# Attention and projections of seven head pairs moved from 128-row matmuls to two 64-row tiles

**Profiler page.** How to read it: one execution, slowest core, us unless ns; L and a number is a source line. 1 busy time by engine, 2 the same in 40 slices (tenths; PEclk the granted TensorE clock), 3 DMA queues, 4 the chain that set the end, 5 groups by cost and what they waited for, 6 DMA issues and landing times.

```text
span 1269.4 us, 31193 instructions; the slowest of 8 cores (1261.8 to 1269.4 us)
## 1 busy us (share of the span) xinstructions
PE 1203.3 (95%) x12544; PEld 710.7 (56%) x12544; DVE 466.3 (37%) x933; ACT 668.3 (53%) x764; POOL 258.7 (20%) x320
## 2 busy tenths in 40 slices
PE   2788999999999999999999989999999999999997
PEld 1565675867758576675755544444444444444443
DVE  5874233342333333333246737512221221122112
ACT  4766888888888888888876631111211121112111
POOL 2022212132122221220015787401000100000001
PEclk9999999999999999999989989999999999999999
DMA  8764444546454444441032237731443144315401
GB/s 269 231 213 122 150 143 149 187 123 194 114 172 164 134 157 137 157 154 29 9 109 72 70 100 235 249 119 50 150 151 115 50 166 149 100 54 173 153 22 63
DMA packets 70813, 170.03 MB, mean 134 GB/s; under 512 B 24208, under 2 KB 24464, under 8 KB 70672
## 3 DMA queue, kind: packets, MB, share of 16 engines
q1 hardware_dynamic: 70672, 168.04, 41.1%
HBM read 136.55 MB, written 27.26 MB: 129 GB/s over the span
## 4 chain that ended last, share of the span: by engine, by line
PE 90%; DVE 4%; issue 2%; ACT 1%; DMA 1%; SPq 0%; DVEq 0%; POOL 0%; ACTq 0%; POOLq 0%
PE ps L732 26%; PE ps L561 14%; PE ps L754 12%; PE ps L605 11%; PE ps L636 11%; PE ps L551 9%; PE ps L646 4%; DVE bst_sb L839 1%; DMA xt<-x 1%; PE ps L717 1%; PE ps L531 1%; DVE rg L922 1%; PE ps L656 0%; ACT xn L775 0%; ACT pt L797 0%
## 5 line engine op out<-in xcount | busy, mean ns | idle before, releaser
L797 ACT ACTIVATE pt<-ps 128x1024 bf16<-128x1024 f32 x576 | 528.9, 974 | 112.8 <-PE ps L605 101.6
L732 PE MATMUL ps<-x2t,gu 128*128 128x512 bf16 x1536 | 336.8, 381 | 0.2 <-DVE x2t L954 0.2
L732 PEld LDWEIGHTS ps<-x2t,gu 128*128 128x128 bf16 x1536 | 150.3, 98 | 180.4 <-issue 3.6
L816 ACT ACTIVATE sil<-ps 128x512 bf16<-128x512 f32 x96 | 57.3, 597 | 294.3 <-PE ps L732 294.3
L636 PEld LDWEIGHTS ps<-vg,pt 128*128 128x128 bf16 x4352 | 168.9, 98 | 65.1 <-issue 34.2
L561 PE MATMUL ps<-xatt,wsl 128*128 128x512 bf16 x768 | 195.4, 384 | 4.8 <-DVE kt L862 3.8
L636 PE MATMUL ps<-vg,pt 128*128 128x65 bf16 x4352 | 186.2, 194 | 13.9 <-DVE on L926 9.6
L605 PE MATMUL ps<-qt,kt 64*128 64x256 bf16 (+1 forms) x2304 | 171.3, 267 | 5.0 <-ACT gates_sb L785 1.9
L1010 DVE TENSOR_TENSOR hT<-sil,ps 128x512 bf16<-128x512 bf16 x96 | 66.0, 688 | 253.4 <-ACT sil L816 253.4
L754 PE MATMUL ps<-wd,hT 128*128 128x512 bf16 x720 | 156.1, 379 | 0.0
L551 PE MATMUL ps<-wsl,xatt 128*128 128x128 bf16 x2048 | 133.8, 219 | 0.3 <-DVE vg L868 0.3
(11 more groups left out here) (56 smaller groups left out, 626.2 us busy)
## 6 DMA issues: line engine op xcount, KB each, us to landing
gu<-gub SPq DMA_DIRECT2D x96, 512.0 KB, 3.3
xt<-x SPq DMA_DIRECT2D x32, 512.0 KB, 6.5
stage<-wqkv SPq DMA_DIRECT2D x24, 512.0 KB, 5.1
stage<-wgate SPq DMA_DIRECT2D x24, 512.0 KB, 6.0
stage<-wup SPq DMA_DIRECT2D x24, 512.0 KB, 6.1
gub<-wbf SPq DMA_DIRECT2D x48, 256.0 KB, 5.9
stage<-wdown SPq DMA_DIRECT2D x24, 512.0 KB, 6.1
rowbuf<-x SPq DMA_DIRECT2D x16, 512.0 KB, 3.7
```

Of the source, the lines that this page charges most:

```text
L732: m = t.matmul(ps[:, 2 * (n % 2) + w, :], gu[:, n % 4, w, dc, :], x2t[:, c, dc, :], start=(dc == 0), stop=(dc == DC - 1))
L797: a.activation(out=dst, in_=src, func=AF.Exp, scale=0.125)._wait_ge(qk_ok, tile + 1).then_inc(exp_ok, 1)
L816: a.activation(out=sil[:, n % 2, :], in_=ps[:, 2 * (n % 2), :], func=AF.Silu, scale=DEQ).then_inc(silu_ok, 1)
```

**Old kernel.**

- time, median of 3: 1271.3 us
- the profiled execution: 1270.95 us, span of its slowest core 1269.4 us
- TensorE busy: 1203.3 us (95%), 12544 matmuls
- ScalarE busy: 668.3 us (53%)
- VectorE busy: 466.3 us (37%)
- exponentials, L797: 528.9 us, 576 instructions
- scores, L605: 171.3 us, 2304 matmuls
- weighted sums, L636: 186.2 us, 4352 matmuls
- k and q pieces, L561: 195.4 us, 768 matmuls of 512 columns
- v pieces, L551: 133.8 us, 2048 matmuls of 128 columns
- feed-forward, first two products, L732: 336.8 us, 1536 matmuls of 512 columns

**Reference program.**

```python
x = x + _layernorm(_attn(_layernorm(x), norm_w, Wq, Wkv, Wout, Wg))
x = x + _layernorm(_ffn(_layernorm(x), w_gate, w_up, w_down))
# attention, per head (n = 4096, d = 64):
sim = einsum('bhid,bhjd->bhij', q, k) * SCALE       # causal mask
out = sigmoid(x @ Wg) * einsum('bhij,bhjd->bhid', softmax(sim), v)
return out @ Wout
```

**Change tried.** For the first seven pairs (ROW_TILES tiles) all matmuls have 64 contraction rows and a place in the array's upper or lower half. Weighted sums are split into a pair of matmuls, upper rows into bank 4, lower rows into bank 5; VectorE copies one and adds the other into an SBUF buffer, and normalises from there. A piece is made in quarters: first four with its upper contraction rows, then four with its lower rows into the same bank; while the lower half makes one piece, the upper half makes the next one. Nine slots of quarters make two pieces, and each half of the array is idle in one of nine. Scores have two buffers (banks 0 to 3) and pieces two (banks 6 and 7). The order is by single tiles: scores of tile t + 1, one or two slots of quarters, weighted sums of tile t - 2 (a slot's first tile one step later). The last pair stays as it was.

```diff
+CYCLE = 9
+NSLOTS = CYCLE * ROW_PIECES // 2 + 3
+def upper_quarter(n):
+    m, k = divmod(n, CYCLE)
+    return (2 * m + k // 4, k % 4) if m < ROW_PIECES // 2 and k < 8 else None
+def lower_quarter(n):
+    m, k = divmod(n - 4, CYCLE)
+    return (2 * m + k // 4, k % 4) if 0 <= m < ROW_PIECES // 2 and k < 8 else None
+def _slots_by_step():
+    made, done = [], 0
+    per_pair = CYCLE * NPIECE // 2
+    for g in range(NG - 1):
+        for t in range(TILES_PER_GROUP):
+            made.append([done])
+            done += 1
+            wanted = per_pair * g + per_pair * (t + 1) // TILES_PER_GROUP
+            unpaired = g * TILES_PER_GROUP + t - 2 in FIRST_TILES
+            left = per_pair * (g + 1) - done - (TILES_PER_GROUP - 1 - t)
+            if done < wanted + 1 + unpaired and left > 0 and done % CYCLE not in (0, 4, 8):
+                made[-1].append(done)
+                done += 1
...
 def score_bank(tile):
-    return 2 * (tile % 3) if tile < THREE_BUFFERS else 2 * (tile % 2)
+    if ROW_TILES <= tile < THREE_BUFFERS:
+        return 2 * (tile % 3)
+    return 2 * (tile % 2)
...
         def piece_bank(g, n):
-            return 5 if g == 0 and n % 2 else 7
+            if g == 0:
+                return 5 if n % 2 else 7
+            return 6 + n % 2
...
+            def piece_quarter(q, r, quarter):
+                g, n = 1 + q // NPIECE, q % NPIECE
+                kind, p = PIECES_NEXT[n]
+                bank = ps[:, piece_bank(g, n), :]
+                rows = slice(64 * r, 64 * r + 64)
+                if kind == "v":
+                    tok = (4 * p + quarter) * 128
+                    for dc in range(DC):
+                        yield t.matmul(bank[:, quarter * 128:(quarter + 1) * 128],
+                                       xatt[rows, dc, tok:tok + 128],
+                                       wsl[rows, g % 2, 2, dc, :],
+                                       start=(r == 0 and quarter == 0 and dc == 0),
+                                       stop=(r == 1 and dc == DC - 1),
+                                       tile_position=(64 * r, 0), skip_group_check=True)
+                else:
+                    for dc in (2 * quarter, 2 * quarter + 1):
...
+                        yield t.matmul(bank, w, rhs, start=(r == 0 and dc == 0),
+                                       stop=(r == 1 and dc == DC - 1),
+                                       tile_position=(64 * r, 0), skip_group_check=True)
+            def project_rows(n):
+                upper, lower = upper_quarter(n), lower_quarter(n)
...
+                for k in range(rounds):
+                    for _ in range(each[0] if upper else 0):
+                        up = next(above)
+                    for i in range(each[1] if lower else 0):
+                        low = next(below)
+                        if lower[1] == 0 and k == 0 and i == 0:
+                            low._wait_ge(upper_ok, lower[0] + 1)
...
+            def weighted_rows(tile):
...
+                    if slot >= 1:
+                        t.wait_ge(sum_ok, slot)
...
+                for kk in range(2):
+                    kb = 2 * i + kk
+                    for s in ((1,) if half else (0, 1)):
                         for h in range(2):
+                            c0 = 512 * h + kk * nq + (0 if half else 128 * s)
+                            for r in range(2):
+                                rows = slice(64 * r, 64 * r + 64)
+                                m = t.matmul(row_sums(r)[:, s, h, :],
+                                             pt[rows, tile % 6, c0:c0 + 128],
+                                             vg[rows, g % 2, kb, 65 * h:65 * h + 65],
+                                             start=(kb == 0 and s == 0 and h == 0),
+                                             stop=(kb == 4 * j + 1 + 2 * s),
+                                             tile_position=(64 * r, 0),
+                                             skip_group_check=True)
+                m.then_inc(pv_ok, 1)
...
+            for step in range(ROW_TILES):
+                g = (step + 1) // TILES_PER_GROUP
+                if (step + 1) % TILES_PER_GROUP == 0:
+                    t.wait_ge(proj_ev, NPIECE * g + NKQ)
+                score_tile(step + 1)
+                for n in PIECE_SLOTS_AT[step]:
+                    project_rows(n)
+                for tile in WEIGHTED_AT.get(step, ()):
+                    weighted_rows(tile)
...
+            def add_row_sums(g, j, chain):
+                slot = NSB * g + j
+                v.wait_ge(pv_ok, TILES_PER_GROUP * g + 2 * SLOT_END[j] + 2)
+                dst = sums[:, slot % 2, :]
+                v.tensor_copy(dst, ps[:, 4, 0:260]).then_inc(dve_chain, 1)
+                v.wait_ge(dve_chain, chain + 1)
+                v.tensor_tensor(dst, dst, ps[:, 5, 0:260], ALU.add).then_inc(sum_ok, 1)
+                return chain + 1
```

More of the change, by code:

```diff
@@ L50 @@
 NKQ = 12
-UNITS_BY_BATCH = [min(2 * NPIECE, -(-2 * NPIECE * (b + 1) // BATCHES_PER_GROUP))
-                  for b in range(BATCHES_PER_GROUP)]
+ROW_TILES = (NG - 1) * TILES_PER_GROUP
+ROW_PIECES = (NG - 1) * NPIECE
+FIRST_TILES = [g * TILES_PER_GROUP + j * (j + 1) for g in range(NG - 1) for j in range(NSB)]
+WEIGHTED_AT = {}
+for _t in range(ROW_TILES):
+    WEIGHTED_AT.setdefault(_t + (3 if _t in FIRST_TILES else 2), []).append(_t)
+CYCLE = 9
[19 more added lines that the diff above has]
+                done += 1
+        assert done == per_pair * (g + 1)
+    made.append([done])
+    made.append([done + 1, done + 2])
+    assert done + 3 == NSLOTS
+    return made
+PIECE_SLOTS_AT = _slots_by_step()
 WUNITS = [("w", 0, k) for k in range(3)] + [("wg",)]
@@ L80, with last_pair_batch, slot_of, slot_ending @@
 NWO_ATT = 28
-THREE_BUFFERS = (NG - 1) * TILES_PER_GROUP + 8
+def last_pair_batch(n):
+    return n - (NG - 1) * BATCHES_PER_GROUP
+def slot_of(n):
+    g, b = divmod(n, BATCHES_PER_GROUP)
+    if 0 <= g < NG and b in SLOT_END:
+        return g, SLOT_END.index(b)
+    return None
+def slot_ending(t):
+    g, k = divmod(t, TILES_PER_GROUP)
+    if 0 <= g < NG - 1 and k % 2 and k // 2 in SLOT_END:
+        return g, SLOT_END.index(k // 2)
+    return None
+THREE_BUFFERS = ROW_TILES + 8
 def score_bank(tile):
-    return 2 * (tile % 3) if tile < THREE_BUFFERS else 2 * (tile % 2)
+    if ROW_TILES <= tile < THREE_BUFFERS:
+        return 2 * (tile % 3)
+    return 2 * (tile % 2)
 def tiles_before_reuse(tile):
@@ L99, in wo_bank @@
     return 5 if unit % 2 else 7
[L102 to L120, removed]
 def build_program():
@@ L169, in build_program @@
         pv_ok = sem("pv_ok")
+        sum_ok = sem("sum_ok")
+        upper_ok = sem("upper_ok")
         on_ok = sem("on_ok")
@@ L212, in build_program @@
         rg = sb(top, "rg", [128, 2, 2, 2], F32)
+        sums = sb(top, "sums", [128, 2, 260], F32)
         minus_half = sb(top, "minus_half", [128, 1], F32)
@@ L283, in o_block, with row_sums @@
             return ps[:, 6, 0:260].rearrange("p (s h c) -> p s h c", s=2, h=2)
+        def row_sums(r):
+            return ps[:, 4 + r, 0:260].rearrange("p (s h c) -> p s h c", s=2, h=2)
         def piece_bank(g, n):
-            return 5 if g == 0 and n % 2 else 7
+            if g == 0:
+                return 5 if n % 2 else 7
+            return 6 + n % 2
         @block.sync
@@ L588, in pe_program @@
                     gate_tiles(s - 1)
[L590 to L602, removed]
-                        for h in range(2):
[L604 to L611, removed]
@@ new lines, in score_tile @@
+            def score_tile(tile):
+                g, nt = divmod(tile, TILES_PER_GROUP)
+                j, i = SLOT_TILES[nt]
+                half = i == 2 * j + 1
+                q0, nq = (256 * j + 128, 128) if half else (256 * j, 256)
+                for kk in range(2):
+                    kb = 2 * i + kk
+                    for h in range(2):
+                        pr = slice(64 * h, 64 * h + 64)
+                        m = t.matmul(ps[:, score_bank(tile) + h, kk * nq:kk * nq + nq],
+                                     kt[pr, g % 2, kb * 128:(kb + 1) * 128],
+                                     qt[pr, g % 2, q0:q0 + nq], start=True, stop=True,
+                                     tile_position=(64 * h, 0))
+                        if kk == 0 and h == 0:
+                            if tile == ROW_TILES + 2:
+                                m._wait_ge(sum_ok, NSB * (NG - 1))
+                            elif tile >= 2:
+                                m._wait_ge(exp_ok, tiles_before_reuse(tile))
+                m.then_inc(qk_ok, 1)
@@ new lines, in piece_quarter @@
+            def piece_quarter(q, r, quarter):
[14 more added lines that the diff above has]
+                    for dc in (2 * quarter, 2 * quarter + 1):
+                        if kind == "k":
+                            w = wsl[rows, g % 2, 1, dc, :]
+                            rhs = xatt[rows, dc, p * 512:(p + 1) * 512]
```

(131 more changed lines are left out.)

**Estimate beforehand.** TensorE was taken as the bound, ScalarE's exponentials as a floor about 10 us lower per pair. Saving 7.2 us less 4.4 gave net 2.8 us a pair, perhaps 5; over seven pairs 20 to 35 us, likeliest 26: 1245 us.

**After the run.** Run time went up by 6.0%.

The kernel after takes 1347.2 us (median), before on the same chips 1272.2 us: ratio 1.060, 95% interval 1.057 to 1.063. It is slower by 6%, where a gain of 20 to 35 us was forecast. The profiled execution has a span of 1346.6 us.

What follows compares the result with a forecast made beforehand.

Steps and rivals of the forecast that it cites:

- TensorE sets the pace of the seven pairs: Attention of the seven pairs: of 77 us per pair TensorE is busy 75.66, ScalarE 66.07, so time must come off TensorE.
- Two tenths of a microsecond go from a batch of two tiles: Scores and weighted sums, TensorE: 0.54 to 0.44 us and 0.60 to 0.50 us; 0.20 x 36 batches saves 7.2 us a pair.
- net 2.8: Attention of the seven pairs: 7.2 us saved less 4.4 us for idle quarters leaves a gain of 2.8 us a pair.
- Each half of the array idle in one slot of nine, 4.4 us a pair: Pieces of the next pair's projection: 40 half pieces go from 35.2 to 39.6 us, a cost of 4.4 us a pair.
- forecast gain of 2.8 to 5: Each of the seven pairs: net 2.8 us gained, perhaps 5 if the short matmuls also hide their weight loads.
- Twice as many matmuls cost nothing if both row tiles run at once: TensorE in the seven pairs: doubling the matmuls adds no time, provided both row tiles run at once.
- The clock, granted in full throughout the pair that was read: TensorE in the pair's window before the change: granted clock 1.00; the prediction named no fall.
- VectorE's extra copy and addition, and two score buffers for three, at no cost: Attention pairs: VectorE's extra work fits its idle time; ScalarE has less room for uneven steps but still slack.
- The way to the other side that was named: Weighted sums: 65-column matmuls in two row tiles don't overlap fully, costing 12 us a pair, ending near 1335 us; no chance given.
- 43 or 53: Weighted sums: supposed ns per pair of 65-column matmuls if overlap fails; 43 ends at about 1297 us, 53 near 1335.

**Why the prediction was wrong.**

The cause: in the attention of the seven head pairs TensorE ran out of instructions. The change turns each matmul of 128 contraction rows into two of 64, each with its weight load, 12544 instructions more; they come in blocks of 256 (16 KB), the next one fetched once the current one has begun. TensorE's waits for nothing that the profile shows rose from 2.3 to 69.3 us in a stretch that grew from 539.9 to 616.7 us, and they end at the borders of such blocks. With the feed-forward weights' transfers thinned to an eighth, and TensorE's program as it was, the kernel took 1282.9 us instead of 1347.2, while the same cut left the kernel before at 1272.6. With half of the sums' matmuls left out it took 1285.8 us, though the time of a step (one tile's scores, a slot of the projection, one tile's sums) stayed at 0.92 us in undisturbed stretches. With both cuts it took 1243.3 us and the waits were 0.2 us.

- **TensorE sets the pace of the seven pairs: right.** Its chain share stayed the greatest, and the exponentials kept their time; but "bound by TensorE" held two things, its columns and its supply of instructions, and only the first was read.
- **Two tenths of a microsecond go from a batch of two tiles, as the drain between 128-row and 64-row work: the size was right.** Forecast were 0.22 us for the scores of a tile and 0.25 us for its sums; in undisturbed stretches they took 0.21 and 0.26 us. With thinned transfers TensorE's busy time in the seven pairs was 513.1 us against 530.8 before, 17.7 us or 2.5 a pair less, near the net 2.8 forecast; against the kernel before with the same thinning (524.0, in a trace that lacks 1% of its matmuls) it is 10.9 us. That the two tenths were a drain was not tried apart. The Trainium skill, "TensorEngine Tiling (Array Packing)", section "Tiling Modes", says that a change of mode drains the engine and that tiles work in parallel. On the second the trace agrees, with 32 ns for two 65-column matmuls in two row tiles, where one in 128 rows cost 31 ns; the first fits what went, and no run here isolates it.
- **Each half of the array idle in one slot of nine, 4.4 us a pair: no miss seen.** A slot of v quarters (each half of the array on a quarter of a piece) took 0.45 us, forecast 0.44 (39.6 us in 90 slots), and nine slots make two pieces as counted. With both cuts a pair took 72.4 us, against 77.1 before (539.9 / 7): 4.7 us less, inside the forecast gain of 2.8 to 5. That figure holds for a kernel with half of the sums' matmuls; with all of them and thin transfers 20.1 us of waits were left and nothing was gained.
- **"Twice as many matmuls cost nothing if both row tiles run at once": this step failed.** It is true of the array and false of what feeds it: the term was put at nothing, and the waits for instructions came to 69.3 us. A block of 256 instructions lasted 8.3 us in the mean before; after, 4.6 us without its waits, and 3.4 us where quarters of v and sums follow each other undisturbed. From a block's begin to the first instruction of the next one, start, transfer and the rest came to 4.1 us in the mean where no data moved, and to 2 us more where the DMA engines were busy over three quarters of the time. So the waits were 0.3 to 1.3 us (median 0.6) where no data moved and 0.5 to 3.4 us (median 2.2) under that traffic.
- **The clock, granted in full throughout the pair that was read: not foreseen to fall.** It was 0.96 in the mean after, with stretches such as 4.2 us at 0.59 behind a wait; with thinned transfers it was 0.99. What it cost can only be estimated: with the same program TensorE was busy 534.6 us at 0.96 and 513.1 us at 0.99, so some 21 us. Of the 76.8 us that the seven pairs lost, 73 are idle time of TensorE (9 us before, 82 after); the shorter matmul work and the slower clock nearly cancel in the rest.
- **VectorE's extra copy and addition, and two score buffers for three, at no cost: a small miss.** TensorE's waits for VectorE and ScalarE rose from 5.4 to 12.4 us, most of them for VectorE's copies of k and q pieces and its masks; what raised them was not tried apart.
- **The way to the other side that was named, 65-column matmuls that don't overlap, was not what happened.** Its 1335 us came near by luck: a pair of them took 32 ns, not 43 or 53.
- **More instructions, more loss:** splitting each 512-column matmul of k and q into two of 256, with the same columns in all, took the ratio to the kernel before from 1.060 to 1.072, and these waits from 69.3 to 79.9 us.

Open: by what the start of a block's transfer is held up while data move (its place in a queue, or a DMA engine that it shares) was not tried apart.

**What to carry to other kernels.**

When a change multiplies instructions for the same work, count instructions per microsecond beside columns: here 256 in some 8 us went nearly unnoticed (2.3 us of waits); 256 in some 6 us, with half of the sums' matmuls left out, cost 31.2 us of waits under the weights' transfers and 0.2 us with them thinned; 256 in some 4.6 us cost 69.3 and 20.1 us. Look for waits put down to "issue", in the middle of work that no semaphore holds, and for the packets of the instruction queue that end them. Bulk transfers that cost a kernel nothing (ratio 1.001 when they are thinned) can cost its successor 5%.

**What had not been expected of the hardware.**

- Two 65-column matmuls in two row tiles take 32 ns together, each with its own weights, and eight single ones in one row tile left the step as long: 0.92 us.
- A block of 256 instructions is fetched only one ahead: the transfer starts 1.6 us after the block ahead has begun where the DMA engines are under a quarter busy, 3.8 us where they are over three quarters busy; where TensorE waits for it, the first instruction runs 1.2 to 1.6 us after it has landed.
- The instruction queue's packets took 0.8% of the DMA engines' time and yet set the pace of the stretch.
